# Attention blocks scored in pairs, with the row steps, the gate and the copies of turned blocks placed anew

**Profile.** One profiled execution on the slowest core, in us unless ns is written; L12 is line 12 of the kernel. 1 busy time (PEld: TensorE's weight loads), 2 busy tenths in 40 slices (PEclk: granted clock), 3 DMA queues, 4 the chain that ended last, 5 costly groups with the idle time before them and its releaser, 6 DMA issues.

```text
span 169.7 us, 4796 instructions
## 1 busy us (share of the span) xinstructions
PE 153.8 (91%) x1754; PEld 128.4 (76%) x1755; DVE 117.9 (69%) x392; ACT 97.8 (58%) x266; POOL 75.0 (44%) x80
## 2 busy tenths in 40 slices
PE   6687799999998999998988897888899999999993
PEld 2456578778886788786877685587799999889992
DVE  2498975668977679976799798937299435635722
ACT  2484688993597784587763825563525436335350
POOL 8149599820638300729735307777410007720000
PEclk9999999999999999999999999999999999999999
DMA  5978999999893689413887168998932211111201
GB/s 114 273 169 223 218 214 206 189 238 204 272 307 43 54 212 225 93 13 23 138 249 182 32 182 233 285 299 255 372 111 62 62 50 42 51 31 35 59 4 31
DMA packets 35367, 25.68 MB, mean 151 GB/s; under 512 B 13744, under 2 KB 31136, under 8 KB 35344
## 3 DMA queue, kind: packets, MB, share of 16 engines
q1 hardware_dynamic: 33376, 22.49, 53.8%
q0 software_dynamic: 1376, 2.14, 6.5%
q10 hardware_dynamic: 592, 0.74, 1.5%
HBM read 11.59 MB, written 4.13 MB: 93 GB/s over the span
## 4 chain that ended last, share of the span: by engine, by line
PE 54%; DVE 22%; DMA 7%; POOL 7%; issue 6%; ACT 2%; ACTq 1%; DVEq 0%; POOLq 0%
PE sc L852 11%; PE sc L1037 8%; PE sc L1022 8%; PE pt L882 8%; DVE probsT L1340 6%; POOL ctxT L723 5%; DMA kT<-slot_in,row_at 4%; PE pt L982 3%; DMA ctxT<-in_ctxT 3%; PE prep_ps L814 3%; PE sc L968 2%; DVE neg_max L1326 2%; PE tile_ps L902 2%; ACT probs L1163 1%; DVE q_sb L1292 1%
## 5 line engine op out<-in xcount | busy, mean ns | idle before, releaser
L1163 ACT ACTIVATE probs<-sc,neg_max 128x32 f32<-128x32 f32 (+7 forms) x128 | 39.5, 378 | 28.0 <-DVE neg_max L1326 15.8
L852 PE MATMUL sc<-windows,q_mix 128*64 128x128 f32 (+7 forms) x512 | 41.1, 299 | 0.6 <-ACT q_mix L1128 0.6
L852 PEld LDWEIGHTS sc<-windows,q_mix 128*64 128x64 f32 x512 | 26.4, 137 | 8.7 <-issue 3.9
L1340 DVE COPY probsT<-pt 128x512 f32<-128x512 f32 (+3 forms) x48 | 24.4, 508 | 8.0 <-PE pt L882 7.3
L882 PE MATMUL pt<-wide,probs 128*128 128x128 f32 (+3 forms) x172 | 25.7, 282 | 3.6 <-ACT probs L1163 3.5
L674 POOL TENSOR_TENSOR q_expand<-q_sb,wide 128x512 f32<-128x512 f32 x14 | 15.4, 1121 | 27.6 <-DVE v_one L1285 22.2
L882 PEld LDWEIGHTS pt<-wide,probs 128*128 128x128 f32 (+3 forms) x172 | 17.8, 131 | 9.2 <-ACT probs L1163 5.3
L1200 ACT ACTIVATE hT<-sc,packed 128x256 f32<-128x256 f32 x32 | 13.4, 471 | 16.8 <-PE sc L1022 16.8
L1539 DVE SCALAR_TENSOR_TENSOR x<-sc,gates,x 128x128 f32<-128x128 f32 x32 | 9.8, 346 | 14.1 <-PE sc L1037 14.1
L1037 PEld LDWEIGHTS sc<-packed,hT 128*128 128x128 f32 x128 | 16.7, 191 | 1.0 <-ACT hT L1200 0.2
L1326 DVE TENSOR_REDUCE neg_max<-sc 128x4 f32<-128x128 f32 (+7 forms) x32 | 16.1, 502 | 1.7 <-PE sc L861 1.3
(11 more groups left out here) (187 smaller groups left out, 260.7 us busy)
## 6 DMA issues: line engine op xcount, KB each, us to landing
packed<-in_packed SPq DMA_DIRECT2D x4, 514.0 KB, 8.1
windows<-kT SPq DMA_DIRECT2D x8, 256.0 KB
slot_in<-zeros SPq DMA_DIRECT2D x1, 2048.0 KB, 9.4
q_mix<-in_packed SPq DMA_DIRECT2D x7, 257.0 KB, 3.0
windows<-kT SPq DMA_DIRECT2D x8, 224.0 KB, 4.8
windows<-kT SPq DMA_DIRECT2D x8, 192.0 KB
windows<-in_packed SPq DMA_DIRECT2D x5, 257.0 KB, 3.4
windows<-kT SPq DMA_DIRECT2D x8, 160.0 KB
```

The source lines that it names most:

```text
L852: pe.matmul(sc[n % 2][HP * half:HP * (half + 1), g, 0:keys], q_mix[:, b % 2, half, s, group, :, :].rearrange("p h r -> p (h r)"), windows[ ...
L1163: last = act.activation(probs[:, n % 3, g * pitch(n):g * pitch(n) + keys], sc[n % 2][:, g, 0:keys], ACT.Exp, bias=neg_max[:, n % 4, g:g + 1])
L1340: last = dve.tensor_copy(out, src)
```

**Timings so far.**

| | before |
|---|---|
| median of 3 runs | 171.44 us (171.28 to 176.08) |
| the profiled execution | 171.84 us, span 169.7 us |
| TensorE matmul busy | 153.8 us (91%) |
| TensorE weight load busy | 128.4 us (76%) |
| VectorE busy | 117.9 us (69%) |
| ScalarE busy | 97.8 us (58%) |
| GpSimd busy | 75.0 us (44%) |
| VectorE copies of turned units (L1340) | 24.4 us, 48 of 508 ns |
| ScalarE copies of turned units (L1145) | 9.5 us, 16 of 593 ns |

**Computes.**

```python
# _L0_xattn_ref, per batch: S = 256, H = 16, dh = 8
QEr = jnp.einsum('bhsd,ld->bhsl', q, Er_s)
Srel = _skew(QEr)
QK = jnp.einsum('bhsd,bhtd->bhst', q, k)
attn = (QK + Srel) / math.sqrt(dh)
attn = jnp.where(causal[None, None], attn, -jnp.inf)
attn = jax.nn.softmax(attn, axis=-1)
out = jnp.einsum('bhst,bhtd->bhsd', attn, v)
...
# _L0_ffn_ref
raw_gate = jax.nn.softmax(jnp.einsum('btd,de->bte', x, gate), axis=-1)
topk_scores, topk_idx = jax.lax.top_k(raw_gate, TOP_K)      # 2 of 8
h = jax.nn.relu(jnp.einsum('btd,edh->beth', x, W1) + b1[None, :, None, :])
expert_out = jnp.einsum('beth,ehd->betd', h, W2) + b2[None, :, None, :]
out = jnp.einsum('bte,betd->btd', gate_topk, expert_out)
...
x = x + _L0_xattn_ref(_layernorm(x, axis=-1), ctx_1024, ctx_1024, ...)
x = x + _L0_ffn_ref(_layernorm(x, axis=-1), ...)
```

**Modification.** From block 6 on, the blocks go in stages of two: TensorE writes the scores of both, then turns the two blocks of the stage before, with a preparation step between the two turns. The last stage's turns come among the first slot tiles. The second row step of the third and fourth batch, the gate, and the count stand directly behind a stage's scores; the count goes to the PSUM bank of the preparation. Values of a tile stand behind the scores of later blocks for the first tiles and behind block 27's for the sixth. The exponents get a fourth buffer. `by_act` gives ScalarE further first units to copy: of blocks 6 and 7 in the first three batches, of block 1 in all but the first, and of blocks 0, 2, 3 and 5 in the last. The table of result rows moves from the blocks to the slot pairs. The load of all experts' weights has a semaphore for each of its four parts. The wait of `exponents` on turned blocks goes back one block further, since there are four buffers.

```diff
@@ -144,7 +144,11 @@
 
 
 
-LAG = 1
+STAGES = ([[n] for n in range(PER_BATCH - 2)]
+          + [[n, n + 1] for n in range(PER_BATCH - 2, BLOCKS, 2)])
+
+TURN_AT = [[]] + STAGES[:-1]
+LAST_TURNS = STAGES[-1]
 
 IN_PARTS = [k >= PARTS_FROM for _, k in ORDER]
 
...
 UNITS_BEFORE = [0]
 for _n in range(BLOCKS):
@@ -164,8 +165,8 @@
 
 def by_act(n, c):
 
-
-    return c == 1
+    b, k = ORDER[n]
+    return c == 1 or b < B - 1 and k in (6, 7) or b and k == 1 or b == B - 1 and k in (0, 2, 3, 5)
 
 
...
@@ -198,19 +199,22 @@
 for _b in range(1, B):
     for _i, _step in enumerate(STEPS):
         PREP_AT[PER_BATCH * (_b - 1) + _i].append((_b, _step))
-PREP_FIRST = {PER_BATCH * _b for _b in range(1, B - 1)}
-
-
-VALUES_AT = {LAST_BLOCK[_u] + 1 + LAG + _u % 2: _u for _u in range(TILES - 1)}
+ROWS_FIRST = {PER_BATCH * _b + 4 for _b in range(1, B - 1)}
+
+VALUES_AT = {5: 0, BLOCKS - 1: TILES - 2}
+for _b in range(1, B):
+    VALUES_AT[PER_BATCH * _b + 3] = 2 * _b - 1
+    if _b > 1:
+        VALUES_AT[PER_BATCH * _b + 1] = 2 * _b - 2
 TILE_AT = [[] for n in range(BLOCKS)]
 for _j in range(B - 1):
-    TILE_AT[LAST_BLOCK[2 * _j] + 4 + LAG].append((_j, VALUES_T, 2 * _j))
-    for _i, _job_step in ((2, (_j, VALUES_T, 2 * _j + 1)), (3, (_j, LN2_T, None)), (4, (_j, GATE, None)),
-                          (5, (_j, COUNT, None))):
-        if _job_step[1] < GATE or _j < ROUTED:
-            TILE_AT[LAST_BLOCK[2 * _j + 1] + 2 + LAG + _i].append(_job_step)
+    TILE_AT[PER_BATCH * (_j + 1)].append((_j, VALUES_T, 2 * _j))
+    TILE_AT[PER_BATCH * (_j + 1) + 3].append((_j, VALUES_T, 2 * _j + 1))
+    TILE_AT[PER_BATCH * (_j + 1) + (5 if _j < ROUTED else 6)].append((_j, LN2_T, None))
+GATE_AT = {PER_BATCH * (_j + 1) + 6: _j for _j in range(ROUTED)}
+COUNT_AT = {PER_BATCH * (_j + 2): _j for _j in range(ROUTED)}
 NORM_AT = {n: j for n in range(BLOCKS) for j, step, u in TILE_AT[n] if step == LN2_T}
-COUNTED_AT = LAST_BLOCK[2 * ROUTED - 1] + 7 + LAG
+TABLES_AT = PER_BATCH * (B - 1)
 
...
                     for i in range(GROUPS // m):
                         mm = pe.transpose(pt[unit % 2][0:m * keys, i * P:(i + 1) * P],
-                                          probs[:, n % 3, m * i * pitch(n) + key0:m * i * pitch(n) + key0 + m * keys],
+                                          probs[:, n % 4, m * i * pitch(n) + key0:m * i * pitch(n) + key0 + m * keys],
                                           ident)
                     mm.then_inc(turned, 1)
...
                 last_unit = UNITS_BEFORE[LAST_BLOCK[u] + 1] - 1
                 pe.wait_ge(turned_copied, copies_count(last_unit, False))
-                if s:
+                if u:
                     pe.wait_ge(act_copied, copies_count(last_unit, True))
+                if s == 0 and b > 1:
+                    pe.wait_ge(tile_copied, tiles_before(b - 1) + (2 if b - 1 < ROUTED else 0))
                 if u == 0:
                     pe.wait_ge(filled, 3)
                 else:
...
                         mm = pe.transpose(tile_ps[:, P * m:P * (m + 1)], pv_sb[:, u % 2, m, :], ident)
                 elif step == LN2_T:
-                    if j + 1 < B:
+                    if j == B - 2:
                         pe.wait_ge(pv_copied, last + 2)
                     pe.wait_ge(xn2_ready, j + 1)
...
                                        start=True, stop=True)
                 elif step == COUNT:
-                    pe.wait_ge(tile_copied, tiles_before(j) + 2)
+                    pe.wait_ge(rows_copied, 4 * (j + 3))
                     pe.wait_ge(chosen_ready, j + 1)
                     width = len(JOBS[j]) * E
-                    pe.matmul(tile_ps[:, 0:width], tri, member[:, JOBS[j][0]:last + 1, :].rearrange("p t e -> p (t e)"),
+                    pe.matmul(prep_ps[:, 0:width], tri, member[:, JOBS[j][0]:last + 1, :].rearrange("p t e -> p (t e)"),
...
                 if e == 0:
                     pe.wait_ge(tile_copied, tiles_before(ROUTED + d) + 1)
-                if i == 0:
-                    pe.wait_ge(packed_loaded, 16 * PACKED_PARTS)
+                if i < E and i % (E // PACKED_PARTS) == 0:
+                    pe.wait_ge(packed_loaded[i * PACKED_PARTS // E], 16)
                 if i < 2:
...
@@ -1057,28 +1065,41 @@
             for i, step in enumerate((Q, Q_T, KV, ROWS_0, ROWS_1)):
                 prep(0, step)
                 keep_clock(WARM[2 + i])
-            for n in range(BLOCKS):
-                scores(n)
-                if n == 0:
+            for i, stage in enumerate(STAGES):
+                for n in stage:
+                    scores(n)
+                if i == 0:
                     prep(0, ROWS_2)
                     prep(0, ROWS_3)
-                if n in VALUES_AT:
-                    values(VALUES_AT[n])
-                if n == 0:
+                if stage[0] in COUNT_AT:
+                    tile(COUNT_AT[stage[0]], COUNT, None)
+                if stage[0] in GATE_AT:
+                    tile(GATE_AT[stage[0]], GATE, None)
+                if stage[0] in ROWS_FIRST:
+                    for b, step in PREP_AT[stage[0]]:
+                        prep(b, step)
+                if stage[-1] in VALUES_AT:
+                    values(VALUES_AT[stage[-1]])
+                if i == 0:
                     keep_clock(WARM[-1], sc[1])
-                if n in PREP_FIRST:
+                for m in TURN_AT[i][:1]:
+                    turn(m)
+                if stage[0] not in ROWS_FIRST:
+                    for b, step in PREP_AT[stage[0]]:
+                        prep(b, step)
+                for m in TURN_AT[i][1:]:
+                    turn(m)
+                for j, step, u in TILE_AT[stage[0]]:
+                    tile(j, step, u)
+                for n in stage[1:]:
                     for b, step in PREP_AT[n]:
                         prep(b, step)
-                for m in TURN_AT[n]:
-                    turn(m)
-                if n not in PREP_FIRST:
-                    for b, step in PREP_AT[n]:
-                        prep(b, step)
-                for j, step, u in TILE_AT[n]:
-                    tile(j, step, u)
+                    for j, step, u in TILE_AT[n]:
+                        tile(j, step, u)
             j = B - 1
             turn_slots(0)
             turn_slots(1)
+            turn(BLOCKS - 2)
             slot_hidden(0)
             slot_hidden(1)
...
                         u = TILE_OF[n]
                         act.wait_ge(turned, UNITS_BEFORE[n] + c + 1)
-                        if u >= 2 and n == FIRST_BLOCK[u]:
+                        if u >= 2 and n < FIRST_BLOCK[u] + 2:
                             act.wait_ge(pv_done, u - 1)
                         if n == FIRST_BLOCK[1]:
                             act.wait_ge(probs_zeroed, 2)
-                        (out, src), = turned_operands(n, c)
-                        act.activation(out, src, ACT.Copy).then_inc(act_copied, 1)
-
-            def exponents(n):
+                        for out, src in turned_operands(n, c):
+                            last = act.activation(out, src, ACT.Copy)
+                        last.then_inc(act_copied, 1)
+
+            def exponents(n, turns):
                 if IN_PARTS[n]:
                     act.wait_ge(first_max_ready, parts_count(n))
                 else:
                     act.wait_ge(max_ready, n + 1)
-                if n >= 3:
-                    act.wait_ge(turned, UNITS_BEFORE[n - 2])
+                if n >= 4:
+                    act.wait_ge(turned, UNITS_BEFORE[n - 3])
                 keys = BLOCK * (ORDER[n][1] + 1)
                 for g in range(GROUPS):
+                    if g == 2:
+                        for m in turns:
+                            act_out(m)
                     if g == 2 and n in VALUES_AT:
                         values_out(VALUES_AT[n])
-                    if g == 2:
-                        for m in TURN_AT[n]:
-                            act_out(m)
                     if g == 2 and IN_PARTS[n]:
                         act.wait_ge(max_ready, n + 1)
-                    last = act.activation(probs[:, n % 3, g * pitch(n):g * pitch(n) + keys],
+                    last = act.activation(probs[:, n % 4, g * pitch(n):g * pitch(n) + keys],
                                           sc[n % 2][:, g, 0:keys], ACT.Exp, bias=neg_max[:, n % 4, g:g + 1])
                 last.then_inc(exp_done, 1)
 
...
@@ -1216,19 +1238,31 @@
                            ).then_inc(probs_zeroed, 1)
             rows_out(0, 0)
             rows_out(0, 1)
-            for n in range(BLOCKS):
-                exponents(n)
-                if n == 0:
+            for i, stage in enumerate(STAGES):
+                for n in stage[:-1]:
+                    exponents(n, [])
+                if stage[0] in ROWS_FIRST:
+                    for b, step in PREP_AT[stage[0]]:
+                        rows_out(b, step - ROWS_0)
+                exponents(stage[-1], TURN_AT[i][:1])
```

(98 more changed lines are left out.)

**Estimate beforehand.** TensorE was taken to bound the kernel where the change acts. Gains of 0.3 us before 84 us, 2.7 + 1.0 in the last batch and 0.3 in the expert stage, less 0.5, gave 171.44 - 3.8 = 167.6 us, range 165.2 to 170.8.

**After the run.** The kernel now needs 3.5% more time.

| | before | after |
|---|---|---|
| first comparison, median of 4 runs each | 173.44 us | 177.82 us |
| ratio, with its 95% interval | | 1.0349 [1.0251, 1.0447] |
| the change run again beside 15 runs of the kernel before | 171.19 us | 174.11 us (4 runs) |
| ratio of that, with its interval | | 1.0167 [1.0132, 1.0203] |
| the profiled execution, and its span | 171.84 and 169.7 us | 177.86 and 176.1 us |

What follows compares the result with a forecast made beforehand.

Steps and rivals of the forecast that it cites:

- The four waits of turns for exponents go, 2.7 us.: Fourth batch, 84 to 108 us: exponents get one more block's time, so four TensorE waits vanish, winning 2.7 us.
- The second layer norm's turn: Last batch: this turn stands later behind its operand, so its wait for VectorE goes, winning 1.0 us.
- The values of the sixth tile are done earlier, so the gathers start 2 to 3 us earlier.: Values finished before block 28's scores rather than after; the gathers, beginning at 102.92 us, start some 2 to 3 us earlier.
- the pair that lands at 121.74 us holds TensorE: After the gathers: TensorE is held by the pair landing at 121.74 us, so the earlier gathers are needed.
- ScalarE is busy 12.03 of 24 us, so it has room for the copies.: Last batch: ScalarE, busy only 12.03 us, can take five copies from VectorE at about 0.5 us each.
- 0.3 us won ahead of the last batch.: Before 84 us: TensorE is busy 21.28 of 22.00 us from 62 us on, so pairing wins only 0.3 us.
- Two turns back to back cost 0.5 us in all; at worst 0.5 us each.: Paired turns: too little time to copy their banks costs about 0.5 us in sum; at worst 0.5 us per pair.
- The rival named: Thirteen pairs each cost TensorE 0.5 us: 6.5 us lost against 4.3 won, 173.6 us; no chance of its own given.

**Why the prediction was wrong.**

**The main cause.** Forecast were 167.6 us, 2% faster; measured were 177.82 us, a ratio of 1.0349 [1.0251, 1.0447] to the kernel before. Two things make that ratio. The first is not of the change: in the profile of the changed kernel TensorE reached the scores of block 3, where nothing had been altered yet, 4.3 us later (25.6 against 21.3 us), after it had worked at its lower clock until about 14 us instead of about 6 us. The other three runs of that comparison have no profile; that they started late too is inferred from their times. Run again beside 15 runs of the kernel before, the changed kernel reached those scores at 20.7 us and took 174.11 against 171.19 us, a ratio of 1.0167 [1.0132, 1.0203]. The second is the change's own 2.9 us, and its main cause is one wait of 2.48 us of TensorE in the last batch, for ScalarE's copy of the sixth tile's values. With those values copied ahead of the turned units on ScalarE and the table of slots made behind the maxima on VectorE, the wait was 0.24 us and the kernel took 171.59 us, a ratio of 1.0022 [0.999, 1.0054] to the kernel before. That is 2.5 us less, for the wait and for what the clock loses behind it; the two moves were made in one run, and their shares are known from the length of the wait alone. The other placements of the change stayed in that run, so they are about even in sum: what pairs took away in waits, they and the moved steps gave back in others.

**"The four waits of turns for exponents go, 2.7 us."** Right. With a second block between a block's scores and its turn, TensorE's waits in turns for exponents fell, behind the scores of block 3, from 3.1 us in six waits to none. The second layer norm's turn, for which 1.0 us was counted, had waited 2.1 us for VectorE in three waits and no longer does. So the waits that were to go did go; the loss came from others. With the same steps in their new places but blocks one by one, the turns waited 6.8 us for exponents and the kernel took 182.89 us; 3.7 us of these are one wait, behind the same table of slots and small copies as the long wait of the change, so that run shows that the new places need the pairs, not what pairs are worth alone.

**"The values of the sixth tile are done earlier, so the gathers start 2 to 3 us earlier."** This step failed, and it is the one that made the change slow: the sum had the operand ready and the wait for it at nothing. It moved TensorE's instruction and took it for granted that its operand would be there. The operand comes over a chain through two engines that keep their program order: VectorE had a residual and the 1.6 us table of slots ahead of the maxima of block 26, ScalarE had the exponents of block 26 and half of block 27's and the four small copies of block 24 (1.09 us) ahead of the values. So the values' turn stood ready and waited 2.48 us; the gathers began at 104.0 us by the start of the kernel before, against its 102.92 us. Giving VectorE its copies back cut the wait to 1.40 us, the 1.09 us of the small copies; with the values ahead of them and the table out of the way it was 0.24 us. Even then the gathers began only 0.8 us earlier than in the kernel before, counted from the scores of block 3, not 2 to 3. Nor was there much to win: "the pair that lands at 121.74 us holds TensorE" was a wait of 0.57 us.

**"ScalarE is busy 12.03 of 24 us, so it has room for the copies."** An average told as if it were a place in the queue. ScalarE had room in sum (15.74 us of 24.00 after the change) and VectorE was relieved (21.28 to 15.25 us); yet with the copies given back to VectorE the kernel took 172.66 us instead of 174.11. Nor were all of them about 0.5 us: block 24's goes in four pieces, 1.09 us. The copies were cheap in busy time and dear in where they stood.

**"0.3 us won ahead of the last batch."** Wrong in sign, by the idle time. Pairs bring steps that feed each other closer together. Between blocks 9 and 25 the first row step waited 1.29 us twice for VectorE's copy of the turned queries, which stood behind a 1.18 us copy; the third row step waited 0.44 us twice and the count 0.67 us twice for ScalarE's copies of the row step before. That is 4.8 us of new waits; the scores of a stage waited another 1.3 us, in two waits, for exponents. Ahead of the last batch alone TensorE's idle time, from the scores of block 3 to those of block 24, rose from 1.5 to 5.0 us. The two waits for the queries, 2.6 us, are as long as the wait that is called the main cause, and they too could be had back in part: with the queries copied first they were 0.6 us and the stretch up to block 27 was 1.3 us shorter, while the whole time fell from 174.11 to 173.34 us, which the intervals do not separate.

**"Two turns back to back cost 0.5 us in all; at worst 0.5 us each."** Low, but near: waits of a turn for the bank's copy were 0.34 us twice and 0.44 us once, 1.1 us. The rival named, 6.5 us of such waits, did not happen, though the time it gives, 173.6 us, is close to the 174.11 us measured: that is luck. The loss came from another place than either the sum or the rival had.

**A cost that was in no term.** With the long wait TensorE's clock falls in some executions. Behind the same 2.48 to 2.49 us of idling one run went on at 2.4 GHz and needed 5.35 us to the scores of block 30, another went on at a granted clock of 0.50 (1.2 GHz) for 6.2 us and needed 7.31 us. Of 18 executions of kernels with this wait 10 had a mean granted clock of 0.98 to 0.99; of 18 in which it was cut to 1.40 or 0.24 us none was under 0.996. The Trainium skill, "TensorE: Matmul & The Clock Gate", section "What's actually happening", says that the chip judges activity in a window that runs free of the kernel, so that one kernel can differ from run to run in when its clock changes. The two runs agree with that: the wait is the same to 0.01 us and the clock is not.

**What stays open.** Why the clock comes up late in some runs was not settled. In nine profiles the record of the granted clock begins between 4.1 and 7.3 us where block 3 was reached at 20.7 to 21.7 us, and at 13.9 and 14.1 us in the two where it was reached at 25.6 and 25.9 us. TensorE had idled 0.51 and 0.74 us for late weights in these two and taken them up at 5.96 and 6.18 us, against 5.24 us without idling in the kernel before; but in another run the weights were taken up at 6.12 us after 0.67 us of idling and the next matmuls were at full rate. The kernel before took 170.2 to 171.8 us in most runs, 172.5 and 173.0 us once each, and 175.5 to 176.6 us in four; that these four started late is likely, but none of them was profiled.

**What to carry to other kernels.**

When an instruction is moved forward, follow its operand back through every engine's own order and date the last copy that it needs, not the matmul before it; here the copy came 2.5 us late through two in-order queues. A load may be moved to an engine that is half idle only at a place where nothing on the critical path stands behind it. Before a difference of a few per cent is explained, compare the two traces at the last point that the change cannot have touched.

**What the runs showed of the hardware.**

- During a wait of 2.48 to 2.49 us of TensorE between busy stretches its granted clock fell to 0.50 in two of four profiled executions, 1.9 us into the wait, and came back 6.8 us later. In the first of them the loss was 2.0 us on top of the wait.
- The start has two levels about 4 us apart, and the clock makes the difference: the same pair of warm-up matmuls took 1.06 us before the clock came up and 0.59 us after, and that was at 4.1 to 7.3 us in seven profiles and at 13.9 and 14.1 us in two. The clock column reads 1.00 all the while (from 4 to 14 us too), since the trace has no record of the clock before it comes up: the lengths of equal instructions told it, the column did not.
- VectorE's two multiplications that build the rest of the first queries (64 partitions by 768) took 2.68 us in the early start of the kernel before, and 4.39 us in the late one, where they ran beside GpSimd's own of the same kind (4.57 us for two); they held the first maxima until 19.58 us, against 14.69 us. The early ones ran beside two other multiplications of GpSimd, which took 2.86 us there and 2.10 us in the late start, alone. Which engine holds up which, and by what, was not tested.
